# First layer of a two-layer attention kernel: row-tiled scores in four banks, one weighing block, sums spread by DMA

**Profile.** The page is one execution under the profiler, slowest core; times in us unless marked ns, Lnnn a source line. Parts: engine busy times, 40 slices in busy tenths (PEclk is TensorE's granted clock), DMA queues, the critical chain, the costliest instruction groups (busy, mean ns, idle before and its releaser), DMA issues.

```text
span 4802.9 us, 136268 instructions
## 1 busy us (share of the span) xinstructions
PE 4579.5 (95%) x40196; PEld 3592.0 (75%) x40196; DVE 3959.4 (82%) x12015; ACT 3806.7 (79%) x11656; POOL 2185.5 (46%) x1950
## 2 busy tenths in 40 slices
PE   4549999999999999999999989999999999999999
PEld 0007777777777777777777767888888888888887
DVE  6767888888888888888888878888888888888888
ACT  3437888888888888888888868888888888888887
POOL 3005555555555555555555543333333333333333
PEclk7869999999999999999999999999999999999999
DMA  8974555555555555555545533444444444444443
GB/s 331 336 273 128 134 137 138 135 133 132 135 138 136 136 132 133 135 139 135 136 131 133 137 98 101 105 106 106 106 106 106 106 106 106 106 106 107 107 105 92
DMA packets 492432, 648.94 MB, mean 135 GB/s; under 512 B 82672, under 2 KB 319600, under 8 KB 492400
## 3 DMA queue, kind: packets, MB, share of 16 engines
q1 hardware_dynamic: 492400, 648.55, 48.9%
HBM read 242.42 MB, written 70.25 MB: 65 GB/s over the span
## 4 chain that ended last, share of the span: by engine, by line
PE 92%; DMA 3%; SPq 2%; DVE 1%; issue 1%; ACT 1%; POOL 0%; POOLq 0%; DVEq 0%; ACTq 0%
PE ps L560 18%; PE ps L576 16%; PE ps L599 11%; PE ps L655 10%; PE ps L539 10%; PE ps L550 5%; PE ps L637 5%; PE ps L585 4%; PE ps L631 3%; PE ps L703 3%; PE ps L691 3%; DMA abuf<-in_ln_b_dram 1%; DMA p_sb<-in_ln_b_dram 1%; PE ps L507 1%; PE ps L665 1%
## 5 line engine op out<-in xcount | busy, mean ns | idle before, releaser
L743 ACT ACTIVATE p_sb<-ps,nmax 128x256 f32<-128x256 f32 x4096 | 1922.9, 481 | 496.7 <-DVE nmax L912 483.7
L912 DVE CUSTOM_DVE_ANT_0 ps<-ps,nbias 128x256 f32<-128x256 f32 x4096 | 1654.7, 448 | 343.9 <-PE ps L550 224.6
L560 PE MATMUL ps<-ident_sb,p_sb 128*128 128x128 f32 x8192 | 1230.5, 273 | 0.4 <-ACT p_sb L743 0.4
L749 ACT ACTIVATE pT_sb<-ps 128x512 f32<-128x512 f32 x1664 | 1003.2, 603 | 123.0 <-PE ps L560 118.8
L560 PEld LDWEIGHTS ps<-ident_sb,p_sb 128*128 128x128 f32 x8192 | 960.1, 141 | 21.7 <-ACT p_sb L743 1.0
L743 ACT ACTIVATION_READ_ACCUMULATOR p_sb<-ps,nmax 128x1 f32 x4096 | 856.9, 209 | 0.0
L576 PE MATMUL ps<-pT_sb,v_sb 128*64 128x256 f32 (+1 forms) x8192 | 829.1, 388 | 0.0
L945 DVE SCALAR_TENSOR_TENSOR qk_sb<-ps,qk_sb 128x512 f16<-128x512 f32 x768 | 528.7, 688 | 200.4 <-ACT qk_sb L767 195.5
L539 PE MATMUL ps<-stacked 128*128 128x256 f16 x4096 | 618.0, 274 | 4.5 <-DMA stacked<-qk_sb 2.8
L422 POOL TENSOR_TENSOR sqr<-x 128x512 f32<-128x512 f32 x128 | 133.3, 1041 | 1004.9 <-DVE x L977 1004.9
L912 DVE DVE_READ_ACCUMULATOR2_ANT nmax<- 128x1 f32 x4096 | 577.3, 141 | 0.0
(11 more groups left out here) (129 smaller groups left out, 8048.5 us busy)
## 6 DMA issues: line engine op xcount, KB each, us to landing
stacked<-qk_sb SPq DMA_DIRECT2D x3072, 64.0 KB, 2.0
stacked<-qk_sb SPq DMA_DIRECT2D x1024, 128.0 KB, 2.3
x_in<-in_x_dram SPq DMA_DIRECT2D x128, 256.0 KB, 3.1
w_in<-in_ln_w_dram SPq DMA_DIRECT2D x128, 256.0 KB, 3.4
b_in<-in_ln_b_dram SPq DMA_DIRECT2D x128, 256.0 KB, 3.6
x_dram<-x SPq DMA_DIRECT2D x128, 256.0 KB, 2.2
ya<-x_dram SPq DMA_DIRECT2D x128, 256.0 KB, 2.7
out_dram<-sq SPq DMA_DIRECT2D x128, 256.0 KB, 2.2
```

Source lines behind the costliest of these rows:

```text
L560: last = nc.tensor.transpose(psT[h % 2][:, u, t * P:(t + 1) * P], p_sb[:, h % 4, t, u * P:(u + 1) * P], ident_sb[:])
L743: nc.scalar.activation(p_sb[:, h % 4, t, :], psS[h % 2][:, t, :], ACT.Exp, bias=nmax[:, par, 2 * h + t:2 * h + t + 1], scale=-1.0, accum_o ...
L749: nc.scalar.activation(pT_sb[:, h], psT[h % 2], ACT.Copy).then_inc(S["pt"], 1)
L912: last = v.tensor_tensor_reduce(psS[h % 2][:, t, :], psS[h % 2][:, t, :], nbias[:, h, t, :], 1.0, BIG, ALU.add, ALU.min, nmax[:, par, 2 * ...
```

**Old kernel.**

| what | before |
|---|---|
| median of 3 runs | 4808.48 us (4806.01 to 4809.22) |
| the profiled execution: time, span | 4804.68 us, 4802.9 us |
| busy: PE, PEld, DVE | 4579.5, 3592.0, 3959.4 us |
| busy: ACT, POOL | 3806.7, 2185.5 us |
| chain that ended last: PE, DMA, DVE, ACT | 92%, 3%, 1%, 1% |
| rows of the first layer in 600 to 2700 us | 216, one each 9.72 us |

**Task.**

```python
q, k, v = proj(wq), proj(wk), proj(wv)              # [head, 64, i, j], from the normalised x
g = sigmoid(proj(wg_w) + wg_b)
scores = einsum('bhcij,bhcik->bhijk', q, k) * scale + bias
a = softmax(scores, axis=-1)
o = g * einsum('bhijk,bhcik->bhcij', a, v)
x = x + einsum('oc,bcij->boij', wrep_w, o) + wrep_b
```

**Modification.** In the first layer only. Scores: each head's queries and keys are read where they were projected, 64 rows high, in three products of high and low parts; the two heads that lie in the upper and lower half of the array are issued in turn, and all four heads have a bank of their own. The scores of heads 0 and 1 of the next row, and its query projection, are issued in the middle and at the end of a row. The turned probabilities have one bank instead of two, and the values are weighed in one block for all heads. The reciprocal sums are turned in 32x32 blocks on VectorE, stored to DRAM, and read back broadcast over the partitions; GpSimd multiplies them in. The stacking DMAs, `turn_sums`, the widening and one VectorE product go.

```diff
+        psS0 = [ps[:, b, :].rearrange("p (t k) -> p t k", t=JT) for b in range(4)]
+        psT0 = ps[:, 4, :].rearrange("p (t j) -> p t j", t=JT)
+        psJ0 = [ps[:, b, :].rearrange("p (t j) -> p t j", t=2) for b in (5, 6)]
...
+            def store_sums(r, par):
+                sp.wait_ge(S0["turned"], r + 1)
+                wait(sp, r_loaded, r * (16 * HH0) - 16 * HH0)
+                sp.dma_start(sums_dram[par].rearrange("c (s j) -> s c j", j=SQ), rturned[:]).then_inc(r_stored, 16)
+
+            def spread_sums(r, par):
+                sp.wait_ge(r_stored, r * 16 + 16)
+                wait(sp, S0["og"], r)
+                for hh in range(HH0):
+                    sp.dma_start(rspread[hh * D0:(hh + 1) * D0],
+                                 sums_dram[par, 0:NH0 * JT].rearrange("(m g t) q -> g m (t q)", m=MT, g=HH0)[hh]
+                                 .partition_broadcast(D0)).then_inc(r_loaded, 16)
...
                 r = b * 4 + k
+                if cur:
+                    store_sums(r, k % 2)
                 if cur and k % 2 == 0 and not (isinstance(b, int) and b * 2 + k // 2 + 2 >= NP):
                     load_pair(b * 2 + k // 2 + 2, k // 2)
-                if nxt:
-                    par = (k + 1) % 2
-                    sp.wait_ge(S0["qe"], r + 2)
-                    for hh in range(HH0):
-                        for a in range(2):
-                            sp.dma_start(stacked0[a * D0:(a + 1) * D0, par, hh, 0],
-                                         qk_sb[hh * D0:(hh + 1) * D0, par, a]).then_inc(l0_stacked[par], 16)
-                    sp.wait_ge(S0["ke"], r + 2)
-                    for hh in range(HH0):
-                        for a in range(2):
-                            sp.dma_start(stacked0[a * D0:(a + 1) * D0, par, hh, 1:3],
-                                         qk_sb[hh * D0:(hh + 1) * D0, par, 2:4]).then_inc(l0_stacked[par], 16)
                 if prv and cur and k % 2 == 1 and not (isinstance(b, int) and b * 2 + k // 2 < 1):
                     store_pair(b * 2 + k // 2 - 1, (k // 2 + 1) % 2)
+                if cur:
+                    spread_sums(r, k % 2)
...
+            def normalise_outputs(r):
+                pool.wait_ge(S0["gate"], r + 1)
+                pool.wait_ge(r_loaded, r * (16 * HH0) + 16 * HH0)
+                wait(pool, S0["out"], r)
+                nc.gpsimd.tensor_tensor(og_sb[:], gr_sb[:], rspread, ALU.mult).then_inc(S0["og"], 1)
...
+            def pair0(i, par, first, out, sums, rest):
+                p = i * 2 + par
+                if first:
+                    center_pair(i, par)
+                if out:
+                    normalise_outputs(p * 2 - 4)
+                if first:
+                    split_pair(i, par)
+                if sums:
+                    sum_pair(i - 2 + (par + 1) // 2, (par + 1) % 2)
+                if out:
+                    normalise_outputs(p * 2 - 3)
+                if rest:
+                    residual_pair(i - 1 + par, 1 - par)
...
-            def scores0(r, h, par, nth):
-                g = r * NH0 + h
-                if h == 0:
-                    pe.wait_ge(l0_stacked[par], nth * (16 * 4 * HH0))
-                wait(pe, S0["exp"], g * 2 - 2)
-                m, hh = h // HH0, h % HH0
+            def scores0(r, m, par):
+
+                wait(pe, S0["exp"], (r * NH0 - NH0 + m * HH0 + HH0) * 2)
                 for t in range(JT):
-                    for a in range(2):
-                        last = mm(psS[h % 2][:, t, :], stacked0[:, par, hh, 0, m, t * P:(t + 1) * P],
-                                  stacked0[:, par, hh, 1 + a, m, :], start=(a == 0), stop=(a == 1))
-                last.then_inc(S0["s"], 1)
+                    for n, (a, c) in enumerate(PARTS):
+                        for hh in range(HH0):
+                            rows = slice(hh * D0, (hh + 1) * D0)
+                            last = mm(psS0[m * HH0 + hh][:, t, :], qk_sb[rows, par, a, m, t * P:(t + 1) * P],
+                                      qk_sb[rows, par, 2 + c, m, :], start=(n == 0), stop=(n == 2))
+                last.then_inc(S0["s"], HH0)
...
+            def turn_probs0(r, h):
+                pe.wait_ge(S0["exp"], (r * NH0 + h) * 2 + 2)
+
+                wait(pe, S0["pt"], r * NH0 + h)
+                for t in range(JT):
+                    for u in range(JT):
+                        last = nc.tensor.transpose(psT0[:, u, t * P:(t + 1) * P],
+                                                   p_sb[:, h, t, u * P:(u + 1) * P], ident_sb[:])
+                last.then_inc(S0["t"], 1)
+
+            def weigh_values0(r, par):
+
+                pe.wait_ge(S0["pt"], (r + 1) * NH0)
+                pe.wait_ge(S0["ve"], r + 1)
+                wait(pe, S0["gate"], r)
+                for m in range(MT):
+                    for u in range(JT):
+                        for hh in range(HH0):
+                            h, lo = m * HH0 + hh, hh * D0
+                            last = mm(psO[lo:lo + D0, m, :], v_sb[:, par, u, h * D0:(h + 1) * D0], pT_sb[:, h, u, :],
+                                      start=(u == 0), stop=(u == JT - 1), skip_group_check=True)
+                last.then_inc(S0["av"], 1)
...
-                for h in range(NH0):
-                    if nxt and h == 0:
-                        if k1 % 2 == 0:
-                            pe.wait_ge(S0["ln"], (b + (k == 3)) * 2 + k1 // 2 + 1)
-                        wait(pe, S0["ge"], r + 1)
-                        project(0, split0["q"]).then_inc(S0["q"], 1)
-                        wait(pe, S0["ve"], r + 1)
-                        project(1, split0["k"]).then_inc(S0["k"], 1)
-                    if cur:
-                        scores0(r, h, k % 2, b * 2 + k // 2 + 1)
-                    if prv and h == 2:
-                        wait(pe, S0["fin"], r - 1)
-                        turn_sums(S0, r - 1, 2)
-                    if cur and h >= 2:
-                        turn_probs(S0, r, h - 2, NH0)
-                    if prv and h < 2:
-                        turn_probs(S0, r - 1, h + 2, NH0)
-                    if prv and h == 1:
-                        weigh_values(S0, r - 1, 0, NH0, D0, (k - 1) % 2)
-                    if prv and h == 2:
-                        weigh_values(S0, r - 1, 1, NH0, D0, (k - 1) % 2)
-                    if nxt and h == 2:
-                        pe.wait_ge(S0["qe"], r + 2)
-                        project(0, split0["g"]).then_inc(S0["g"], 1)
-                    if nxt and h == 3:
-                        pe.wait_ge(S0["ke"], r + 2)
-                        for t in range(JT):
-                            for n, (a, c) in enumerate(PARTS):
-                                last = mm(psJ[1][:, t, :], xr[a][:, t * P:(t + 1) * P], split0["v"][:, c, :],
-                                          start=(n == 0), stop=(n == 2))
-                        last.then_inc(S0["v"], 1)
-                    if prv and h == 3:
-                        pe.wait_ge(S0["gate"], r)
-                        for m in range(MT):
-                            last = mm(psJ[2][:, 0, :], wrep_sb[:, m, :], og_sb[:, m, :],
-                                      start=(m == 0), stop=(m == MT - 1))
-                        last.then_inc(S0["out"], 1)
+                two_on = not (isinstance(r, int) and r + 2 >= H)
+                k2 = (k + 2) % 4
+                xr2 = [xparts[:, k2 // 2, a, (k2 % 2) * W:(k2 % 2 + 1) * W] for a in range(2)]
+                if nxt and not cur:
+                    pe.wait_ge(S0["ln"], 1)
+                    project(0, split0["q"], xr).then_inc(S0["q"], 1)
+                if nxt:
+                    wait(pe, S0["ve"], r + 1)
+                    project(1, split0["k"], xr).then_inc(S0["k"], 1)
+                if cur:
+                    scores0(r, 1, k % 2)
+                if prv:
+                    weigh_values0(r - 1, (k - 1) % 2)
+                if cur:
+                    turn_probs0(r, 0)
+                if nxt:
+                    pe.wait_ge(S0["qe"], r + 2)
+                    project(0, split0["g"], xr).then_inc(S0["g"], 1)
+                if cur:
+                    turn_probs0(r, 1)
+                if nxt:
+                    pe.wait_ge(S0["ke"], r + 2)
+                    scores0(r + 1, 0, (k + 1) % 2)
+                    for t in range(JT):
+                        for n, (a, c) in enumerate(PARTS):
+                            last = mm(psJ0[1][:, t, :], xr[a][:, t * P:(t + 1) * P], split0["v"][:, c, :],
+                                      start=(n == 0), stop=(n == 2))
+                    last.then_inc(S0["v"], 1)
+                if cur:
+                    turn_probs0(r, 2)
+                if prv:
+                    if nxt:
+                        pe.wait_ge(S0["ge"], r + 2)
+                    else:
+                        pe.wait_ge(S0["fin"], r - 1)
+                    pe.wait_ge(S0["og"], r)
+                    for m in range(MT):
```

(197 more changed lines are left out.)

5 lines of the change are left out of this document (2 added, 3 removed).

**Estimate beforehand.** The prediction took a chain of waits across TensorE, ScalarE and VectorE, with one bank for turned probabilities, to bound the first layer: rows from 9.7 to about 10.85 us, 254 times 1.13, 285 us more, giving 5095 us, range 4940 to 5210.

**Effect.** The edit cost 7.0% of the run time.

| what | before | after |
|---|---|---|
| median | 4808.85 us (4 runs, 4806.01 to 4809.58) | 5144.34 us (4 runs, 5136.1 to 5146.57) |
| the profiled execution: time, span | 4804.68, 4802.9 us | 5143.54, 5141.8 us |
| one row of the first layer, 600 to 2700 us | 9.72 us (216 rows) | 10.99 us (191 rows) |

The ratio is 1.0696, with a 95% interval of 1.0677 to 1.0714: the change makes the kernel slower by 335 us. A count of rows in a window is off by up to one row. The spacing of the reciprocals (one a row) over the whole layer is sharper: the first of the 256 starts at 382.5 us before and 381.6 after, the last at 2857.8 and 3190.6, so that a row takes 9.71 and 11.02 us. The first layer is 334 us longer by this, the whole of the difference; the second layer is untouched.

A forecast was written before the change was run, and what follows sets the result against it.

The forecast's parts named there:

- the sums' way: First layer: reciprocal sums going through DRAM and GpSimd's product; claimed to have time enough, so adding nothing to a row.
- TensorE would stop being the bound: First layer: TensorE, busy throughout before, was expected to wait some 2.7 us of each row.
- The cycle: One first-layer row, from head 2's exponentials to the next row's, followed across three engines; claimed to close at 10.9 us.
- the high queries: Step after the queries' projection behind turning 3; claimed to run from 8.7 to 9.3 us in the row.
- VectorE's low parts of the queries: Step on VectorE after the high queries, 0.7 us, claimed to pass before head 2's maximum (0.9 us).
- The half-height scores: First-layer score matmuls on TensorE: if run side by side, 16 become 12 slots, saving 0.44 us a row.
- The allowance of 0.6 us for starts and ends: Time added to turning 1 and the next row's scores (0.44 and 0.65 us) before the maximum.
- The price for the whole: First layer: 254 rows, each 1.13 us longer, or 285 us more for the kernel.
- the last part of the cycle: End of the row, from high queries at 8.7 through low queries (0.7) and head 2's maximum (0.9) to 10.9 us.
- The 8.85 us: Row time if TensorE stayed the bound, 0.87 us less a row, giving 4590 us; chance of faster 0.15.

**Why the prediction was right.**

**The main cause.** The kernel became slower because one bank for the turned probabilities, together with the fixed order on three engines, closed a chain of 11.0 us a row, where TensorE's work had set 9.7. Each turning of a head's probabilities must wait until ScalarE has copied the one before out of the bank, and ScalarE takes its work in a fixed order. With only a second bank given back the kernel took 4898.2 us, against 5144.3 with one and 4808.9 before: 246 of 335 us. With one bank and nothing but ScalarE's order changed (head 0's copy before head 3's exponentials) it took 4941.9 us. With only VectorE's low part of the keys put behind a maximum it took 5050.2 us. None of the three takes any computation away, so it isn't the amount of work that sets the row. The 89 us that two banks leave belong to a second limit, the sums' way: with two banks and the sums' store, loads and product left out (and with them the division) the kernel took 4739.0 us.

**That TensorE would stop being the bound: right.** In the same 2100 us it was busy for all of them before and for 1767 after, at a granted clock of 1.00 both times. That is 1.74 us a row without work, where the prediction said that it waits some 2.7; its own numbers give only 10.85 - 8.85 = 2.0.

**The cycle, followed by durations of the kernel before: right, 10.9 forecast and 11.01 measured in the timeline of one row.** From the start of head 2's exponentials the steps were forecast at 1.3 (head 3's exponentials), 2.25 (the copy of head 0's turned probabilities), 5.5 (head 0's exponentials of the next row) and 8.7 (ScalarE's copy that makes the high parts of the queries); the timeline has 1.24, 2.16, 5.47 and 8.53. In part the sum is better than its terms: by the high queries it was 0.17 us too long, behind them 0.28 too short, and the two nearly cancel.

**That VectorE's low parts of the queries stand last before the maximum of head 2: wrong in the releaser.** In the timeline of that row they were done at about 1514.45 us, and the scores of heads 2 and 3 at 1514.43. The maximum started at 1514.63, and the view names the scores, some 0.2 us after their end. Either line of work closes the cycle at nearly the same time, which is why the sum held, and that they come so close is luck: the forecast did not follow the scores of heads 2 and 3 at all.

**The half-height scores: side by side, as forecast, but nothing saved.** Two heads' scores are 12 instructions in 0.83 us, of which one alone takes 0.27, so one every (0.83 - 0.27)/11 = 0.05 us: the halves do run side by side, since full-height ones come every 0.11. But TensorE loses some 0.1 us ahead of such a block and 0.15 behind it. Counted in the timeline from where the work before gives up TensorE (the turning of head 1, 1507.49 + 4 x 0.11 = 1507.93) to the start of the work behind (1508.82), two heads take 0.89 us, and 0.85 at the other place (1512.84 + 6 x 0.11 = 1513.50 to 1514.35), where the forecast had 0.65; in the kernel before two heads took 2 x 0.44 = 0.88. So no gain of 0.44 us a row from the scores is to be seen. The allowance of 0.6 us for starts and ends, which the forecast had beside the 0.65, took the losses up.

**That the sums' way has time enough: right for this kernel.** Left out altogether, it gave 7 us, within the spread of the runs. But it was hidden, not free: with two banks the same omission gave 159 us. GpSimd's product takes 1.27 us, and behind the normalisation of a pair of rows it comes late in every second row: with two banks TensorE waited for it 102 times in 208 rows, up to 1.7 us.

**The price for the whole, 285 us: 15% low.** The forecast was 5095 us and the time is 5144, in the range of 4940 to 5210. The difference was 335 us, 1.32 us over 254 rows against 1.13. Of the 0.19 us a row that are missing, 0.05 were lost when the sum of 10.9 was taken as 10.85, and 0.11 are the sum itself (11.01 measured); the rest is within the rounding of the row's time before. The term that was too small is the last part of the cycle, from the high queries to head 2's exponentials: 2.2 us forecast, 1515.61 - 1513.13 = 2.48 measured. From the start of the low queries to that of the maximum it took 0.87 us and not 0.7, since the scores released the maximum later; with two banks and without the sums' way, where the scores were done 0.2 us before the low queries, it took 0.68. From the maximum to the exponentials it took 0.98 and not 0.9, and 0.03 came ahead of the low queries.

**Where the expected gain is.** With the second bank and without the sums' way the kernel took 4739.0 us, 70 us below before, 9.46 us a row. This kernel leaves the division out, so it is no version to use, but it shows that what was taken off TensorE (0.44 us of transposes, and a little by weighing in one block) can be had only when neither the bank nor GpSimd holds the row. The 8.85 us that were forecast for TensorE's work alone count 0.44 us for the half-height scores that did not come; without them they are 9.28. In each row TensorE still waited 0.4 us for VectorE's final sum, which must empty the bank that the next query projection fills. This wait has come with another bank that was given up and that the prediction passed over: by the program, the projections and the output product had three banks before, one of them the output's own, and have two now. No run gave the third back.

The Trainium skill, page "TensorEngine Tiling (Array Packing)", section "Gotcha 1: PSUM Pressure", says that row tiles have to write to different PSUM banks and that row tiling so raises the pressure on PSUM. The traces agree as far as they go: with two heads side by side all four heads have banks of their own, and the bank that was paid for this cost 246 us in this order of the work, where the tiling took no time off TensorE. No run here put two row tiles into one bank.

The Trainium skill, page "GPSIMD Engine Reference", section "4.1 Engine selection", rates a two-input elementwise operation on GpSimd about twice as slow as on VectorE. Here a product of 128x512 took 1271 ns on GpSimd and a like one 692 ns on VectorE before (one of its inputs from PSUM), 1.8 times.

What stays open: how much each of the two turnings that wait (1 and 3) costs by itself was not tried, nor was the row tiling alone in the kernel before. What is left of the loss with head 0's copy moved forward (133 us), and GpSimd's product merely put ahead of the normalisation, were not tried either.

**What to carry to other kernels.**

Before a change that frees the bottleneck engine at the price of a buffer, follow one full iteration across all in-order engines, with the distances of starts from the trace and every wait that the single buffer adds; the result is a floor on the iteration that busy shares don't show, and here it was right to 1%. An engine whose wait vanishes when its work is left out in one setting and not in another was hidden behind a longer chain, so a part should be judged again once the first limit is gone. If a chain is the limit, try a move in the order first: one line moved, the copy of head 0's turned probabilities ahead of head 3's exponentials, gave back 202 of 335 us.

**What the runs showed of the hardware.**

Two half-height f16 matmuls (64 rows, 256 columns) in the upper and lower half of the array overlap fully: an instruction every 0.05 us against 0.11 us for full height. Less expected was what it costs to begin and to end such a block: about 0.1 us ahead of it and 0.15 behind it, in which the weight loads idle for 0.17 to 0.21 us, shown as "issue". Around 12 instructions this takes all that the overlap wins (0.85 to 0.89 us for two heads, 0.88 in the old way). Why the engine pauses there was not isolated by a run, but a wait on a semaphore isn't needed for it: the values' projection follows the scores without any wait in the program, and its weight loads idled 40.3 us in 191 rows, 0.21 a row, all the same. What remains there is the change from 64 rows to 128. The weight loads of full height that follow others of full height, without a wait for another engine, show 10 to 13 us of idle time in the same 2100. Nor is it peculiar to half height: in the kernel before, the weight loads of the gate projection, which follow the values' product with its 64 columns, idled 83.1 us in 216 rows, 0.39 each time, also under "issue".
